# Layer norm, attention and feed-forward on eight cores: who transposes the normalised tokens in the first stage

**Profiler page.** How to read it: one execution, slowest core, us unless ns; L and a number is a source line. 1 busy time by engine, 2 the same in 40 slices (tenths; PEclk the granted TensorE clock), 3 DMA queues, 4 the chain that set the end, 5 groups by cost and what they waited for, 6 DMA issues and landing times.

```text
span 4928.3 us, 90808 instructions; the slowest of 8 cores (4890.3 to 4928.3 us)
## 1 busy us (share of the span) xinstructions
PE 4684.5 (95%) x34944; PEld 2677.6 (54%) x34944; DVE 1264.9 (26%) x2424; ACT 2610.3 (53%) x2481; POOL 167.0 (3%) x238
## 2 busy tenths in 40 slices
PE   1899999799999999999989999999999999999898
PEld 0444444344555555555556666666666666666544
DVE  2555554012333333333331000030000120000210
ACT  1222221002444444444488888888888888888400
POOL 0000000000000000000000000000000000000011
PEclk9999999899999999999999999999999999999999
DMA  9555554753545554555477787754444544444655
GB/s 211 158 147 151 151 163 112 202 144 80 132 121 130 122 130 124 131 123 132 105 202 149 157 176 169 171 165 132 107 124 113 151 139 108 130 108 109 181 141 131
DMA packets 368093, 694.03 MB, mean 141 GB/s; under 512 B 68603, under 2 KB 250875, under 8 KB 339835
## 3 DMA queue, kind: packets, MB, share of 16 engines
q1 hardware_dynamic: 316077, 565.89, 37.3%
q0 software_dynamic: 33696, 117.46, 16.5%
q10 hardware_dynamic: 17904, 4.86, 0.6%
HBM read 607.22 MB, written 164.77 MB: 157 GB/s over the span
## 4 chain that ended last, share of the span: by engine, by line
PE 89%; DMA 6%; DVE 2%; ACT 1%; issue 1%; SPq 0%; ACTq 0%; DVEq 0%; POOL 0%; POOLq 0%
PE pO L349 18%; PE pF L312 18%; PE st L334 17%; PE pF L410 17%; PE st L272 9%; PE st L299 4%; DMA xh<-x_full 3%; PE st L285 2%; PE pF L253 1%; DMA x1c<-out 1%; DMA v_d<-osv 1%; DVE stat L606 1%; DMA bf_sb<-bff 1%; ACT xn L554 1%; ACT PT L540 1%
## 5 line engine op out<-in xcount | busy, mean ns | idle before, releaser
L540 ACT ACTIVATE PT<-st,shift_b 128x1024 bf16<-128x1024 f32 x2048 | 2265.7, 1115 | 872.5 <-PE st L334 870.6
L349 PEld LDWEIGHTS pO<-vb,PT 128*128 128x128 bf16 x16384 | 1095.3, 98 | 511.0 <-issue 51.2
L349 PE MATMUL pO<-vb,PT 128*128 128x129 bf16 x16384 | 1266.6, 220 | 7.4 <-DVE xs L780 0.7
L334 PE MATMUL st<-qb,kb 128*128 128x512 bf16 x4096 | 1219.5, 379 | 20.4 <-ACT PT L540 19.3
L410 PE MATMUL pF<-Wf,xn2T 128*128 128x512 bf16 x4096 | 1132.5, 379 | 3.5 <-DVE fo L789 2.5
L312 PE MATMUL pF<-slot,Wq 128*128 128x512 bf16 x4096 | 1035.8, 379 | 0.0
L410 PEld LDWEIGHTS pF<-Wf,xn2T 128*128 128x128 bf16 x4096 | 391.8, 98 | 444.2 <-issue 8.3
L312 PEld LDWEIGHTS pF<-slot,Wq 128*128 128x128 bf16 x4096 | 380.1, 98 | 366.6
L789 DVE COPY fo<-pF 128x512 f32<-128x512 f32 x128 | 88.5, 691 | 1698.1 <-PE pF L417 1698.1
L272 PE MATMUL st<-ring,Wk 128*128 128x512 bf16 x2048 | 454.1, 380 | 0.0
L334 PEld LDWEIGHTS st<-qb,kb 128*128 128x128 bf16 x4096 | 340.9, 98 | 191.4 <-issue 29.9
(11 more groups left out here) (61 smaller groups left out, 1569.0 us busy)
## 6 DMA issues: line engine op xcount, KB each, us to landing
Wf<-wfb_d SPq DMA_DIRECT2D x192, 512.0 KB, 5.6
xh<-x_full SPq DMA_DIRECT2D x60, 1024.0 KB, 8.6
vb<-v_d SPq DMA_DIRECT2D x32, 1040.0 KB, 9.4
xnT_d<-ring SPq DMA_DIRECT2D x16, 2048.0 KB, 9.6
Wq<-wq POOLq DMA_DIRECT2D x32, 1024.0 KB, 9.0
slot<-xnT_d SPq DMA_DIRECT2D x16, 2048.0 KB, 19.5
tab<-cs_q SPq DMA_DIRECT2D x128, 256.0 KB, 3.8
tab<-ss_q SPq DMA_DIRECT2D x128, 256.0 KB, 4.6
```

The lines of the kernel that those rows point to most:

```text
L334: mm = t.matmul(st[p % 2][:, c * 512:(c + 1) * 512], keys[:, (2 * p + c) * 128:(2 * p + c + 1) * 128], qb[u % 2][:], start=True, stop=True)
L349: mm = t.matmul(pOt[b][:, 0:129], PT[G % NPT][:, c * 512 + b * 128:c * 512 + b * 128 + 128], vb[kk % 2][:, 2 * p + c, 0:129], start=(p == ...
L540: s.activation(PT[G % NPT][:], st[p % 2][:], AF.Exp, scale=1.0 / math.sqrt(128.0), bias=shift_b[:, 0:1]).then_inc(s_exp, 1)
```

**Starting point.**

| what | us |
|---|---|
| median of 2 timed runs (5263.6 to 5437.16) | 5350.38 |
| time of the profiled execution | 4929.86 |
| its span, slowest core (cores 4890.3 to 4928.3) | 4928.3 |
| PE busy over the span | 4684.5 (95%) |
| DVE busy | 1264.9 (26%) |
| ACT busy | 2610.3 (53%) |
| DMA, mean rate | 141 GB/s |

**Computes.**

```python
def _layernorm(x, eps=1e-5):
    m = jnp.mean(x, axis=-1, keepdims=True); v = jnp.var(x, axis=-1, keepdims=True)
    return (x - m) / jnp.sqrt(v + eps)

def attn(x, wq, bq, wk, bk, wv, bv):              # x: 4 x 4096 x 4096, 32 heads, 8 KV heads of 128
    xq = (x @ wq + bq).reshape(B, S, H, D)
    xk = (x @ wk + bk).reshape(B, S, KV, D)
    xv = (x @ wv + bv).reshape(B, S, KV, D)
    q, k = rope(xq), rope(xk)
    k, v = jnp.repeat(k, 4, axis=2), jnp.repeat(xv, 4, axis=2)
    scores = jnp.einsum('bqhd,bkhd->bhqk', q, k) / sqrt(D)
    return jnp.einsum('bhqk,bkhd->bqhd', softmax(scores), v).reshape(B, S, E)

x = x + attn(_layernorm(x), wq, bq, wk, bk, wv, bv)
x = x + ffn(_layernorm(x), gate, kernel, bias, lora_A, lora_B, ...)   # x @ kernel + bias + LoRA terms
```

**Change tried.** Token tiles 6 to 31 are turned by one DMA each, a DMA transpose of 128 x 4096 bf16 from `xn` into the ring, issued on the SyncE queue; tiles 0 to 5 stay with TensorE and VectorE. The function `turned` is the wait for a tile, whichever way it was transposed. TensorE waits for all four tiles of a group ahead of its first K matmul (before, it waited batch by batch). The DMAs of a group's third and fourth tile wait for the V tile whose half of the ring slot they overwrite, and all wait for the DRAM copy of that slot's earlier contents.

```diff
--- before.py
+++ after.py
@@ -33,6 +33,7 @@
 SG0 = 48
 FMM = 33
 VP = 130
+JP = 6
 NFG = 32
 
 
@@ -185,6 +186,7 @@
     s_xp = [sem(f"xp{i}") for i in range(4)]
     s_bs, s_st, s_ln, s_r, s_nm, s_app = (sem(n) for n in ("bs", "stt", "ln", "r", "nm", "app"))
     s_tp, s_te = sem("tp"), sem("te")
+    s_xt = [sem(f"xt{i}") for i in range(6)]
     s_wk = [sem(f"wk{h}") for h in range(KV)]
     s_wv = [sem(f"wv{i}") for i in range(2)]
     s_k, s_kr, s_kt = (sem(n) for n in ("k", "kr", "kt"))
@@ -252,6 +254,13 @@
             e = 8 * b + c
             tr = t.transpose(psT[i % 2][:, c * 128:(c + 1) * 128], xn[j % 2][:, e * 128:(e + 1) * 128], idb[:])
         tr.then_inc(s_tp, 1)
+
+    def turned(eng, j):
+
+        if j < JP:
+            eng.wait_ge(s_te, 4 * j + 4)
+        else:
+            eng.wait_ge(s_xt[j % 6], 16 * (j // 6))
 
     def pe_stage_a(t):
         t.wait_ge(s_cst, 16 * 7)
@@ -266,13 +275,16 @@
                     t.wait_ge(s_wk[h], 16)
                 if i >= 2:
                     t.wait_ge(s_kr, i - 1)
+                if h == 0 and n >= 1:
+                    for j in range(4 * n, 4 * n + 4):
+                        turned(t, j)
                 for e in range(EC):
-                    if h == 0 and e % 8 == 0:
-                        t.wait_ge(s_te, 4 * (4 * n + 3) + e // 8 + 1)
+                    if h == 0 and e % 8 == 0 and n == 0:
+                        t.wait_ge(s_te, 4 * 3 + e // 8 + 1)
                     mm = t.matmul(psK[i % 2], Wk[h][:, e, :], ring[:, sl, e, :],
                                   start=(e == 0), stop=(e == EC - 1))
-                    if e == 16 and n + 1 < NG:
-                        pe_transposes(t, 4 * n + 4 + h // 4, h % 4)
+                    if e == 16 and n == 0:
+                        pe_transposes(t, 4 + h // 4, h % 4)
                 mm.then_inc(s_k, 1)
             for tc in range(4):
                 j = 4 * n + tc
@@ -284,8 +296,6 @@
                 for e in range(EC):
                     mm = t.matmul(psV[j % 2], ring[:, rs, e, (tc % 2) * 128:(tc % 2) * 128 + 128], Wv1[:, e, :],
                                   start=(e == 0), stop=(e == EC - 1))
-                    if tc >= 2 and e % 8 == 0 and n + 1 < NG:
-                        pe_transposes(t, 4 * n + 4 + tc, e // 8)
                 mm.then_inc(s_v, 1)
 
     def pe_stage_a2(t):
@@ -475,8 +485,10 @@
 
     def act_apply(s, j):
         s.wait_ge(s_nm, j + 1)
-        if j >= 2:
+        if 2 <= j < JP + 2:
             s.wait_ge(s_tp, 4 * (j - 1))
+        elif j >= JP + 2:
+            turned(s, j - 2)
         for half in (0, 1):
             k = 2 * j + half
             buf, landed, count = xhalf(k)
@@ -621,9 +633,6 @@
         i = 4 * j + b
         q = j // 2
         v.wait_ge(s_tp, i + 1)
-        if b == 0 and q >= 3:
-            v.wait_ge(s_v, 2 * q - 4)
-            v.wait_ge(s_sp[q % 3], 16 * (q // 3))
         v.tensor_copy(ring[:, q % 3, 8 * b:8 * b + 8, (j % 2) * 128:(j % 2) * 128 + 128],
                       psT[i % 2].rearrange("p (c t) -> p c t", t=128)).then_inc(s_te, 1)
 
@@ -715,7 +724,7 @@
                     dve_krope(v, 8 * n + h - 1)
                 if h == 4 and more:
                     dve_nm(v, a + 2)
-                if more:
+                if n == 0:
                     dve_tevict(v, a + h // 4, h % 4)
                 if h == 2 and more:
                     dve_stats(v, a + 2)
@@ -727,20 +736,10 @@
             dve_vevict(v, 4 * n)
             if n + 2 < NG:
                 dve_stats(v, a + 4)
-            if more:
-                dve_tevict(v, a + 2, 0)
             dve_vevict(v, 4 * n + 1)
-            if more:
-                for b in (1, 2, 3):
-                    dve_tevict(v, a + 2, b)
             if n + 2 < NG:
                 dve_nm(v, a + 4)
-            if more:
-                dve_tevict(v, a + 3, 0)
             dve_vevict(v, 4 * n + 2)
-            if more:
-                for b in (1, 2, 3):
-                    dve_tevict(v, a + 3, b)
             dve_vevict(v, 4 * n + 3)
             if n + 2 < NG:
                 dve_stats(v, a + 5)
@@ -903,8 +902,17 @@
                     osv[a % 3][:]).then_inc(s_ov[a % 3], 16)
 
     def sp_spill(y, q):
-        y.wait_ge(s_te, 8 * q + 8)
+        turned(y, 2 * q)
+        turned(y, 2 * q + 1)
         y.dma_start(xnT_d[q], ring[:, q % 3, :, :].rearrange("p e t -> p (e t)")).then_inc(s_sp[q % 3], 16)
+
+    def sp_turn(y, j):
+
+        q = j // 2
+        y.wait_ge(s_app, 2 * j + 2)
+        y.wait_ge(s_v, j - 5)
+        y.wait_ge(s_sp[q % 3], 16 * (q // 3))
+        y.dma_start_transpose(ring[:, q % 3, :, (j % 2) * 128:(j % 2) * 128 + 128], xn[j % 2][:]).then_inc(s_xt[j % 6], 16)
 
     def sp_slot(y, gi):
         g = A2G[gi]
@@ -967,11 +975,16 @@
         nx = 12
         for n in range(NG):
             more = n + 1 < NG
+            if 1 <= n and more:
+                sp_turn(y, 4 * n + 4)
             sp_kstore(y, 8 * n)
             for k in (nx, nx + 1):
                 if k < 64:
                     sp_xload(y, k)
-            for h in range(1, 4):
+            sp_kstore(y, 8 * n + 1)
+            if 1 <= n and more:
+                sp_turn(y, 4 * n + 5)
+            for h in range(2, 4):
                 sp_kstore(y, 8 * n + h)
             for k in (nx + 2, nx + 3):
                 if k < 64:
@@ -986,7 +999,11 @@
             for k in (nx + 4, nx + 5):
                 if k < 64:
                     sp_xload(y, k)
+            if more:
+                sp_turn(y, 4 * n + 6)
             vstore(y, 4 * n)
+            if more:
+                sp_turn(y, 4 * n + 7)
             vstore(y, 4 * n + 1)
             for k in (nx + 6, nx + 7):
                 if k < 64:
@@ -1223,7 +1240,8 @@
         g.wait_ge(s_app, 4)
         g.dma_start(Wv1[:].rearrange("p e q -> p (e q)"), wv[0]).then_inc(s_wv[0], 16)
         g.wait_ge(s_app, 64)
-        g.wait_ge(s_tp, 4 * 32)
+        turned(g, 30)
+        turned(g, 31)
         g.dma_start(Wv2[:].rearrange("p e q -> p (e q)"), wv[1]).then_inc(s_wv[1], 16)
         g.wait_ge(s_kt, 4 * 64)
         pool_wq(g, 0)
```

**After the run.** New time over old: 0.9951, so close to no change.

| | before | changed |
|---|---|---|
| median of all timed runs, us | 4933.22 (10 runs, lowest 4925.73) | 4910.16 (11 runs, lowest 4899.3) |
| span of the profiled execution, slowest core | 4928.3 | 4909.0 |
| PE busy | 4684.5 | 4636.6 |
| DVE busy | 1264.9 | 1199.7 |
| DMA packets, mean rate | 368093, 141 GB/s | 475412, 147 GB/s |

The ratio of the changed kernel to the one before is 0.9951, with a 95% interval of 0.9940 to 0.9963: 0.5% faster, some 24 us. The 5350 us given ahead of the prediction was the middle of two executions 7% and 10% above the lowest one of the same kernel; the executions of the changed kernel from 5042 us up had one or the other die at a lower granted clock (0.87 to 0.95 in place of 0.99), and executions of this kind are left out of the ratios.

A forecast was written before the change was run, and what follows sets the result against it. TensorE was taken to set the first stage's pace, with room on DMA: at most 103 us removed, 40 us lost to queueing, a net gain near 60 us from 5350 us, likeliest 5290 us, range 5180 to 5570 us.

The forecast's parts named there:

- The level: Whole kernel: the likeliest time of 5290 us, set from the 5350 us given beforehand and a net gain near 60 us.
- What the change removes: First stage, TensorE: transpose batches and the wait for VectorE's eviction, 15.2 us in each of seven groups, some 103 us at most.
- The price of a transfer: DMA transpose of one tile: 4096 packets of 256 bytes at 26 ns each, about 7 us a tile, 27 us a group.
- That just fits: A group's last transpose has two V tiles, about 13.8 us, to land before TensorE needs it; 40 us lost to queueing.
- The other side: First-stage DMA: a transposing packet costs twice to three times; 180 us more, near 5530 us; slower by over 2% 0.36.

**Why the prediction was wrong in its time and right in its direction.**

The prediction was 5290 us, range 5180 to 5570, a gain of about 60 us, most likely within 2%. Measured were 4910 us against 4933 us, a ratio of 0.9951 (0.9940 to 0.9963), a gain of 24 us.

**Main cause of the outcome.** The work taken from TensorE came back as lateness of the loads. Moving the transposes to DMA shortened TensorE's own work in a group of four tiles from 90.0 to 82.9 us, but the changed kernel's groups last 92.9 us on average, against 95.9 before. The four transposes a group raised the DMA share of the stage from 0.53 to 0.88, and loads of x that share the engines come late (8.1 us from issue to landing before, 9.8 after, and issued later): VectorE waits for them in the statistics (149.9 us in place of 53.9 on one core from 195 to 760 us), ScalarE behind it, and TensorE for its PSUM banks. With half of every load left out and all transposes in place, the groups fell to 83.4 us and the kernel to 4844.95 us, ratio 0.9837; with 4.2 MB of stores more a group they rose to 100.6 us. With the loads moved out of the transposes' queue to ScalarE's they stayed at 93.8 us. With plain copies of the same bytes in place of the transposes, which hold the queue for 0.65 us in place of 11.6, the groups still lasted 90.1 us. So it is the traffic together, and neither what a transpose does beyond a copy nor its place in the queue alone. What the runs don't separate is whether the engines' load or the time that a single load takes decides: halving the loads changed both (5.5 us to land in place of 9.8).

**The level.** This is the step that put the time outside the range. The time was put near 5290 us because the two timed runs had 5350.38 us as their middle. The profiled execution of the same kernel took 4929.86 us, and its granted clock was 0.99; it was the better base, and the ten runs known later have a median of 4933.22. With the forecast gain of 60 us taken from that median the time would have been 4873 us, 37 us from what was measured.

**What the change removes.** The prediction took 15.2 us a group, 103 us in all: 7.2 of batches and 8.0 of a wait for VectorE's eviction with slower matmuls behind it. The batches were right: the kernel before takes 90.0 us a group when nothing waits, the last group of the changed one 82.9, a difference of 7.1. The rest was mis-sized and put down to the wrong thing. Averaged over all cores the kernel before lost 5.9 us a group, not 8.0 as in the one group read, and the loss belonged to late loads: with only the issue of the loads moved to ScalarE, transposes still on TensorE, it vanished on all cores: every group lasted 90.0 us on the six whose granted clock was 1.00 in this stage, and TensorE did not wait on the other two either. The profile row of the 5.14 us wait named the eviction as what ended it; the eviction stood in VectorE's order behind statistics that had waited 9.55 us for a load. Summed, (95.9 - 82.9) x 6 + 3.6 = 82 us could be had, not 103.

**The price of a transfer.** Estimated at 7 us of all engines a tile and 81 us of engine time a group; measured 7.7 us on the mean of eight cores (7.2 to 8.5), and 82.5 us a group on core 5. The price held. That the sum came so close is in part luck: on that core the transposes took 31.7 us a group in place of 27, the loads and stores 50.8 in place of 54. The estimate came from packets of 271 bytes at 26 ns. A plain copy of the same pieces costs 5.9 us on the mean of eight cores, 5.9 x 16 / 4096 = 23 ns a packet, a transpose 30 ns. The Trainium skill, in Advanced Engine Details and Errata, section "X-Bar Transpose (TRN2)", holds that such transposes "are as fast as regular DMAs"; against a copy in the same pieces they took 1.2 to 1.5 times the engine time here, by core (mean 1.3), landed after 15.4 us against 12.7 on core 5, and held the issuing queue 11.6 us against 0.65, so the measurement decides against it for this case.

**"That just fits".** This was the step that failed in the mechanism. 81 us of DMA in a group of 81 was said to fit with a loss of 40 us in all to queueing. The loss was 10.0 us in each of six groups, 60 us. The prediction looked for it at the last transpose of a group, which has two V tiles to land; TensorE waited for the ring only 3.7 us in the stage on core 5. The loads paid: there are three half-tile buffers for them, and a load can be issued only when one is free, so a load that lands late is not made up for by idle engines before it. (This last reason follows from the kernel's waits; no run with more buffers shows it.) Sum: 82 - 60 = 22 us, and the ratio gives 24. Both sizes of the forecast were off, 103 for 82 and 40 for 60, and both made the gain too large: 60 us against 24.

**The other side.** The strongest way to a slower kernel, transposes at two to three times the price with 180 us lost, didn't come; the price was 1.3 times that of a copy and 1.1 times the estimate of 7 us. How near it was is shown by the run with each ring slot stored twice: 4.2 MB more a group turned the gain into a ratio of 1.0046.

**What stays open.** With half of the tiles by DMA (share 0.70) 4.0 us a group are still lost, with plain copies at 0.81 7.2 us, with half loads at 0.79 only 0.5. So the share alone doesn't give the loss; where a load stands and how long it is may count as well, and no run separates these two. A run with both changes, two tiles by DMA and the loads on ScalarE, wasn't made.

**What to carry to other kernels.**

When work goes from a busy engine to DMA, add up the engine time of one stage period and compare it with the period that is aimed at; here, at 82 us of engine time for a period of 83, the transfers that paid were the loads, which feed an in-order chain over three engines, and not the new ones. Before a wait is booked as the gain of a change, follow it back past the engine named: here the wait for the eviction was a load's, and moving the issue of the loads brought the kernel before to 90.0 us a group with no transpose moved. And where the timed runs and the profiled execution of one kernel disagree (here 5350 and 4930 us), find out why before one of them is taken as the base.

**What the runs showed of the hardware that was not expected.**

- A DMA transpose of 128 x 4096 bf16 held the SyncE queue for 4.9 us at the least, 11.6 in the middle, 21.2 at the most (core 5), and less where the engines had more room: 6.6 us in the middle with half of every load left out. The plain copy of the same bytes in the same 256-byte pieces: 0.65 us in the middle. What stands behind a transpose in that queue is issued after it, as two loads were behind one that held the queue for 18.75 us.
- 1 MB in 256-byte pieces inside SBUF, beside the loads and stores of this stage: 5.9 us of all engines as a copy (5.3 to 7.0 by core), 7.7 us as a transpose (7.2 to 8.5), estimated from the shares of the queue.
- TensorE without any wait stayed at the high level of its clock, 2.4 GHz, for the whole stage on core 5 (granted clock 1.00 from 200 to 740 us in the runs with half loads and with the loads of the kernel before on ScalarE). With waits it was 0.98 in the changed kernel and 0.92 with the slots stored twice, on the same core. Being without waits was not enough everywhere: with the loads of the kernel before on ScalarE, cores 2 and 3 never waited and had 0.81.
